# A mixture-of-experts gate as two fp32r matmuls with the tokens streaming, and VectorE's gate chain cut into parts

## What was changed

The gate's product is turned round. Its weights are padded to a 128x128 tile per round, in which every block of 32 columns holds the high part of the round's 4 expert columns, then their low part. They are built once, between the first two sequences of attention, and GpSimd copies the next round's tile to `wg_now` in unit 5. TensorE multiplies this tile with the 512 tokens of `cur_hi` and then of `cur_lo`, two fp32r matmuls into one bank. The logits then lie with experts on partitions; VectorE turns four 32x128 strips in 32x32 blocks and adds the high and low parts. Its chain is cut in six parts: part 0 (the turning) at the end of unit 3 or 7, parts 1 to 4 between the `low` operations of the next unit (4 or 0), part 5 behind that unit's `shares`. The tanh and `weights` move from that unit to the one after it. The order of the tokens in `cw_dram`'s rows follows the new layout.

```diff
@@ -318,7 +325,7 @@
-        GATE = 12
+        GATE = 14
         LAST = UNITS - 1
         def loops(eng, body):
...
@@ -372,7 +379,7 @@
             def spread(k, q):
                 sp.wait_ge(dve_gate, (q * ROWS + k) * GATE + GATE)
                 for g in range(TILES):
-                    sp.dma_start(cw_dram[k].rearrange("e (t g x) -> g t e x", g=TILES, x=32)[g],
+                    sp.dma_start(cw_dram[k].rearrange("e (g t x) -> g t e x", g=TILES, x=32)[g],
                                  cwT[k][32 * g:32 * g + TILES * E, :]).then_inc(cw_out, 16)
                 sp.wait_ge(cw_out, (q * ROWS + k) * (16 * TILES) + 16 * TILES)
                 for e in range(E):
...
@@ -554,13 +561,13 @@
             def gate(k, r, q):
                 if isinstance(q, int) and q == 0 and k == 0:
-                    pe.wait_ge(act_cur, 1)
+                    pe.wait_ge(dve_clo, 1)
                 else:
                     pe.wait_ge(pool_clo, q * ROWS + k)
-                for t in range(TILES):
-                    last = nc.tensor.matmul(ps[6][:, t * E:(t + 1) * E], cur[k][:, t * P:(t + 1) * P],
-                                            wg_sb[:, bass.ds(r * E, E)], start=True, stop=True)
-                last.then_inc(pe_gate, 1)
+                pe.wait_ge(pool_wg, q + 2)
+                after(pe, dve_gate, (q * ROWS + k - 1) * GATE + 1)
+                nc.tensor.matmul(ps[6][:, :], wg_now[:, :], cur_hi[k][:, :], start=True, stop=False)
+                nc.tensor.matmul(ps[6][:, :], wg_now[:, :], cur_lo[k][:, :], start=False, stop=True).then_inc(pe_gate, 1)
             def hidden(n, q):
                 k, e = divmod(n, E)
...
@@ -706,6 +713,13 @@
                 step(-1, s)
             for s in range(PAIRS):
                 step(0, s)
+            act.wait_ge(ld_ffn, 16 * (3 + TILES))
+            act.wait_ge(pool_wg, 1)
+            by_row = wg_sb[:, :].rearrange("p (r e) -> p r e", e=E)
+            wide = wg_all[:, :, :].rearrange("p r (a x) -> p r a x", x=32)
+            for a in range(TILES):
+                last = nc.scalar.copy(wide[:, :, a, 0:E], by_row)
+            last.then_inc(act_wg, 1)
             with act.Fori(1, B - 1) as b:
                 for s in range(PAIRS):
                     step(b, s)
...
@@ -727,7 +741,7 @@
                 nc.scalar.copy(hid_hi[n % 2][:, c, :], ps[c][:, :]).then_inc(act_hi, 1)
             def gate_tanh(n, q):
-                act.wait_ge(dve_gate, (q * ROWS + n // E) * GATE + 10)
+                act.wait_ge(dve_gate, (q * ROWS + n // E) * GATE + 12)
                 nc.scalar.activation(th[:, :, :], gap[:, :, :], ACT.Tanh).then_inc(act_tanh, 1)
             def load(k, pb):
...
@@ -743,11 +757,11 @@
                     gelu(n, q, 0)
                     gelu(n, q, 1)
                     high(n, q, 0)
+                    if n % E == 1:
+                        gate_tanh(n, q)
                     gelu(n, q, 2)
                     high(n, q, 1)
                     gelu(n, q, 3)
-                    if n % E == 0:
-                        gate_tanh(n, q)
                     high(n, q, 2)
                     high(n, q, 3)
                     if first and n == 2 and there(pb - 1):
...
@@ -908,6 +922,12 @@
             dve.wait_ge(ld_x[1], 16)
             for s in range(PAIRS):
                 step(0, s)
+            dve.wait_ge(act_wg, 1)
+            by_row = wg_sb[:, :].rearrange("p (r e) -> p r e", e=E)
+            wide = wg_all[:, :, :].rearrange("p r (a x) -> p r a x", x=32)
+            for a in range(TILES):
+                last = nc.vector.tensor_tensor(wide[:, :, a, E:2 * E], by_row, wide[:, :, a, 0:E].bitcast(F32), ALU.subtract)
+            last.then_inc(dve_wg, 1)
             with dve.Fori(1, B - 1) as b:
                 for s in range(PAIRS):
                     step(b, s)
...
@@ -916,34 +936,47 @@
             step(B, 0)
-            def gates(k, r, q):
+            def gates(k, r, q, part):
                 base = (q * ROWS + k) * GATE
                 by_j = logit[:, :, :].unsqueeze(2).to_broadcast([P, TILES, E, E])
                 by_e = logit[:, :, :].unsqueeze(3).to_broadcast([P, TILES, E, E])
-                dve.wait_ge(pe_gate, q * ROWS + k + 1)
-                nc.vector.tensor_tensor(logit[:, :, :], ps[6][:, 0:TILES * E].rearrange("p (t e) -> p t e", e=E),
-                                        bg_sb[:, bass.ds(r, 1), :, :].rearrange("p r t e -> p (r t) e"), ALU.add).then_inc(dve_gate, 1)
-                dve.wait_ge(dve_gate, base + 1)
-
-                nc.vector.tensor_tensor(gt[:, :, :, :], by_j, by_e, ALU.is_gt).then_inc(dve_gate, 1)
-                nc.vector.tensor_tensor(eq[:, :, :, :], by_j, by_e, ALU.is_equal).then_inc(dve_gate, 1)
-                dve.wait_ge(dve_gate, base + 3)
-                nc.vector.tensor_tensor(eq[:, :, :, :], eq[:, :, :, :],
-                                        earlier[:, :, :].unsqueeze(1).to_broadcast([P, TILES, E, E]), ALU.mult).then_inc(dve_gate, 1)
-                dve.wait_ge(dve_gate, base + 4)
-                nc.vector.tensor_tensor(gt[:, :, :, :], gt[:, :, :, :], eq[:, :, :, :], ALU.add).then_inc(dve_gate, 1)
-                dve.wait_ge(dve_gate, base + 5)
-                nc.vector.tensor_reduce(rank[:, :, :], gt[:, :, :, :], AX_X, ALU.add).then_inc(dve_gate, 1)
-                dve.wait_ge(dve_gate, base + 6)
-                nc.vector.tensor_scalar(chosen[:, :, :], rank[:, :, :], 2.0, 0.5, ALU.is_lt, ALU.mult).then_inc(dve_gate, 1)
-                dve.wait_ge(dve_gate, base + 7)
-                nc.vector.tensor_tensor(picked[:, :, :], logit[:, :, :], chosen[:, :, :], ALU.mult).then_inc(dve_gate, 1)
-                dve.wait_ge(dve_gate, base + 8)
-                nc.vector.tensor_reduce(pair_sum[:, :], picked[:, :, :], AX_X, ALU.add).then_inc(dve_gate, 1)
-                dve.wait_ge(dve_gate, base + 9)
-
-                nc.vector.scalar_tensor_tensor(out=gap[:, :, :], in0=pair_sum[:, :].unsqueeze(2).to_broadcast([P, TILES, E]),
-                                               scalar=-1.0, in1=logit[:, :, :], op0=ALU.mult, op1=ALU.add).then_inc(dve_gate, 1)
+                if part == 0:
+                    dve.wait_ge(pe_gate, q * ROWS + k + 1)
+                    for g in range(TILES):
+                        rows = slice(32 * g, 32 * g + 32)
+                        last = nc.vector.transpose(turned_logit[rows, :, :].rearrange("p t x -> p (t x)"), ps[6][rows, P * g:P * g + P])
+                    last.then_inc(dve_gate, 1)
+                if part == 1:
+                    dve.wait_ge(dve_gate, base + 1)
+                    nc.vector.tensor_tensor(logit[:, :, :], turned_logit[:, :, 0:E], turned_logit[:, :, E:2 * E], ALU.add).then_inc(dve_gate, 1)
+                if part == 2:
+                    dve.wait_ge(dve_gate, base + 2)
+                    nc.vector.tensor_tensor(logit[:, :, :], logit[:, :, :],
+                                            bg_sb[:, bass.ds(r, 1), :, :].rearrange("p r t e -> p (r t) e"), ALU.add).then_inc(dve_gate, 1)
+                    dve.wait_ge(dve_gate, base + 3)
+
+                    nc.vector.tensor_tensor(gt[:, :, :, :], by_j, by_e, ALU.is_gt).then_inc(dve_gate, 1)
+                    nc.vector.tensor_tensor(eq[:, :, :, :], by_j, by_e, ALU.is_equal).then_inc(dve_gate, 1)
+                if part == 3:
+                    dve.wait_ge(dve_gate, base + 5)
+                    nc.vector.tensor_tensor(eq[:, :, :, :], eq[:, :, :, :],
+                                            earlier[:, :, :].unsqueeze(1).to_broadcast([P, TILES, E, E]), ALU.mult).then_inc(dve_gate, 1)
+                    dve.wait_ge(dve_gate, base + 6)
+                    nc.vector.tensor_tensor(gt[:, :, :, :], gt[:, :, :, :], eq[:, :, :, :], ALU.add).then_inc(dve_gate, 1)
+                if part == 4:
+                    dve.wait_ge(dve_gate, base + 7)
+                    nc.vector.tensor_reduce(rank[:, :, :], gt[:, :, :, :], AX_X, ALU.add).then_inc(dve_gate, 1)
+                    dve.wait_ge(dve_gate, base + 8)
+                    nc.vector.tensor_scalar(chosen[:, :, :], rank[:, :, :], 2.0, 0.5, ALU.is_lt, ALU.mult).then_inc(dve_gate, 1)
+                if part == 5:
+                    dve.wait_ge(dve_gate, base + 9)
+                    nc.vector.tensor_tensor(picked[:, :, :], logit[:, :, :], chosen[:, :, :], ALU.mult).then_inc(dve_gate, 1)
+                    dve.wait_ge(dve_gate, base + 10)
+                    nc.vector.tensor_reduce(pair_sum[:, :], picked[:, :, :], AX_X, ALU.add).then_inc(dve_gate, 1)
+                    dve.wait_ge(dve_gate, base + 11)
+
+                    nc.vector.scalar_tensor_tensor(out=gap[:, :, :], in0=pair_sum[:, :].unsqueeze(2).to_broadcast([P, TILES, E]),
+                                                   scalar=-1.0, in1=logit[:, :, :], op0=ALU.mult, op1=ALU.add).then_inc(dve_gate, 1)
             def weights(n, q):
                 dve.wait_ge(act_tanh, q * ROWS + n // E + 1)
...
@@ -982,9 +1015,11 @@
```

(34 more changed lines are left out.)

## The computation

```python
# x: 8 sequences of 512 tokens with 128 features; R = 4 rounds, E = 4 experts, F = 512, top 2
h = _layernorm(x) * (1 + ca) + sa
x = x + ga * _L0_attn_ref(h, ...)          # 16 heads of 64, causal softmax
h = _layernorm(x) * (1 + cb) + sb
# the feed-forward part, on cur = h
for r in range(R):
    flat = cur.reshape(-1, h)
    logits = flat @ Wg[r] + bg[r]           # the gate: 128 features to 4 experts
    vals, idx = jax.lax.top_k(logits, TOPK)
    w = jax.nn.softmax(vals, axis=-1)
    cw = jnp.sum(jax.nn.one_hot(idx, E) * w[..., None], axis=1)
    hmid = jax.nn.gelu(jnp.einsum('nh,ehf->enf', flat, W1) + b1[:, None, :])
    y = jnp.einsum('enf,efh->enh', hmid, W2) + b2[:, None, :]
    cur = cur + jnp.einsum('ne,enh->nh', cw, y)
x = x + gb * cur
```

## Where the time went without the edit

| what | value |
|---|---|
| median of 3 runs | 1463.4 us (1462.62 to 1464.44) |
| profiled execution | 1461.95 us, span 1460.2 us |
| PE, PEld busy | 1410.8 us (97%), 1050.8 us (72%) |
| DVE, ACT, POOL busy | 1014.8 us (69%), 1057.2 us (72%), 650.8 us (45%) |
| granted TensorE clock, mean | 0.991 |
| chain that ended last | PE 80%, issue 8%, DVE 4%, POOL 4%, ACT 2% |
| POOL L1138, add of a share, 128x512 | 128 times, mean 1291 ns |
| ACT L731, tanh of the gate | mean 241 ns |

### Profiler output for the unedited kernel

The page is one execution under the profiler, slowest core; times in us unless marked ns, Lnnn a source line. Parts: engine busy times, 40 slices in busy tenths (PEclk is TensorE's granted clock), DMA queues, the critical chain, the costliest instruction groups (busy, mean ns, idle before and its releaser), DMA issues.

```text
span 1460.2 us, 27925 instructions
## 1 busy us (share of the span) xinstructions
PE 1410.8 (97%) x7566; PEld 1050.8 (72%) x7566; DVE 1014.8 (69%) x2770; ACT 1057.2 (72%) x2428; POOL 650.8 (45%) x875
## 2 busy tenths in 40 slices
PE   6999999999999999998899999999999999999997
PEld 4666666666666666665688887788878888788886
DVE  5767677676676758574677676667766676777766
ACT  5767676767676767674777877777777778778785
POOL 4566656665656565655432323232323323233232
PEclk9999999999999999999899999999999999999999
DMA  7000000000000000000010111111121101111011
GB/s 185 3 1 2 2 1 0 1 0 1 0 0 1 0 1 0 0 1 1 29 59 29 58 33 64 38 58 49 38 65 37 58 29 58 37 65 58 30 58 44
DMA packets 37923, 43.60 MB, mean 30 GB/s; under 512 B 13717, under 2 KB 19402, under 8 KB 37834
## 3 DMA queue, kind: packets, MB, share of 16 engines
q1 hardware_dynamic: 37690, 42.29, 9.2%
q10 hardware_dynamic: 144, 0.39, 0.1%
HBM read 40.31 MB, written 2.36 MB: 29 GB/s over the span
## 4 chain that ended last, share of the span: by engine, by line
PE 80%; issue 8%; DVE 4%; POOL 4%; ACT 2%; SPq 0%; DMA 0%; DVEq 0%; POOLq 0%; ACTq 0%
PE bank L489 10%; PE bank L458 10%; PE bank L474 9%; PE bank L591 7%; PE bank L576 7%; PE bank L578 6%; PE bank L577 6%; PE bank L593 6%; PE bank L592 6%; PE bank L405 4%; PE bank L403 4%; PE bank L404 4%; POOL cur L1138 2%; POOL prob L1074 1%; PE bank L561 1%
## 5 line engine op out<-in xcount | busy, mean ns | idle before, releaser
L959 DVE TENSOR_TENSOR hid_lo<-bank,hid_hi 128x512 fp32r<-128x512 f32 x512 | 340.3, 687 | 200.6 <-ACT hid_hi L727 192.5
L722 ACT ACTIVATE bank<-bank,biasT 128x512 f32<-128x512 f32 x512 | 342.6, 669 | 168.7 <-PE bank L578 165.9
L1138 POOL TENSOR_TENSOR cur<-cur,share 128x512 f32<-128x512 f32 x128 | 165.3, 1291 | 505.8 <-DVE share L967 505.7
L1074 POOL TENSOR_SCALAR prob<-prob,rinv 128x256 f32<-128x256 f32 (+3 forms) x512 | 263.5, 538 | 204.4 <-DVE rinv L806 203.7
L793 DVE CUSTOM_DVE_ANT_0 neg_s<-bank,mask 128x256 f32<-128x256 f32 (+3 forms) x512 | 231.2, 488 | 170.6 <-PE bank L458 133.2
L673 ACT ACTIVATE prob<-neg_s,negmax 128x256 f32<-128x256 f32 (+3 forms) x512 | 282.5, 554 | 40.0 <-DVE negmax L793 40.0
L727 ACT CAST hid_hi<-bank 128x512 fp32r<-128x512 f32 x512 | 294.5, 612 | 0.0
L576 PE MATMUL bank<-cur_hi,w_hi 128*128 128x512 f32 x512 | 203.4, 397 | 9.5 <-DVE hid_lo L959 7.7
L489 PEld LDWEIGHTS bank<-ident,prob 128*128 128x128 f32 x1280 | 137.7, 141 | 94.4 <-issue 63.7
L591 PE MATMUL bank<-hid_hi,w_hi 128*128 128x512 f32 x512 | 203.6, 398 | 1.3 <-DVE share L967 1.3
L577 PE MATMUL bank<-cur_lo,w_hi 128*128 128x512 f32 x512 | 202.0, 394 | 0.0
(11 more groups left out here) (124 smaller groups left out, 1936.8 us busy)
## 6 DMA issues: line engine op xcount, KB each, us to landing
cwb<-expert_weights SPq DMA_DIRECT2D x128, 256.0 KB, 3.8
expert_weights<-cwT SPq DMA_DIRECT2D x128, 2.0 KB
out_x<-x_sb SPq DMA_DIRECT2D x8, 256.0 KB, 2.3
w_raw<-in_L_ffn_W SPq DMA_DIRECT2D x1, 1024.0 KB, 12.4
prob<-in_L_attn_Q_w SPq DMA_DIRECT2D x1, 512.0 KB, 5.9
prob<-in_L_attn_K_w SPq DMA_DIRECT2D x1, 512.0 KB, 7.3
prob<-in_L_attn_V_w SPq DMA_DIRECT2D x1, 512.0 KB, 4.2
prob<-in_L_attn_O_w SPq DMA_DIRECT2D x1, 512.0 KB, 5.8
```

The source lines that it names most:

```text
L722: nc.scalar.activation(ps[c][:, :], ps[c][:, :], ACT.Gelu_apprx_tanh, bias=biasT[:, b1:b1 + 1]).then_inc(act_hid, 1)
L959: nc.vector.tensor_tensor(hid_lo[n % 2][:, c, :], ps[c][:, :], hid_hi[n % 2][:, c, :].bitcast(F32), ALU.subtract).then_inc(dve_lo, 1)
```

## Expected

The prediction took TensorE's matmuls to set the feed-forward stage's time. From 1463.4 us it took 14 us for cheaper gates, added 20 us of stalls and 1 us of set-up: 1470 us, range 1449 to 1483 us.

## Timing with the edit

The kernel now needs 0.72% less time.

The changed kernel takes 1453.2 us (median of 4 runs, 1451.72 to 1454.68) against 1463.9 us (median of 4), a ratio of 0.9928 with a 95% interval of 0.9911 to 0.9945: 10.7 us less. Its profiled execution took 1451.72 us, with a span of 1450.0 us and a mean granted TensorE clock of 0.994.

A forecast was written before the change was run, and what follows sets the result against it.

The forecast's parts named there:

- The gate's price: TensorE, feed-forward stage: a gate costs 0.90 us, two streamed fp32r matmuls 0.46 us; 0.44 us freed per gate, 14 us.
- The set-up: Extra set-up work for the new gate weights: eight small operations, costing at most 1 us.
- The hold by GpSimd's add: VectorE, right behind a share: GpSimd's 1.29 us add should hold the chain's last part, and the softmax's tanh waits.
- The size of the stall: TensorE behind each gate: a stall of 0.4 to 0.9 us, say 0.65 us, 20 us in 31 gates.
- The delay: ScalarE at the tanh: tanh done near 1112.1 where ScalarE would have gone on at about 1110.4, 1.7 us lost.
- The slack: ScalarE: 1.26 us of slack in a unit to absorb the late tanh, from 156.0 us in 124 waits.
- The term itself: TensorE's stall per gate: 1.7 us lost against 1.26 us of slack, put at 0.65 us.
- The later weights: Expert weights leave about 4 us later, which the share two units on should just bear.
- the way to the low side: Add does not hold the last part, tanh done near 1111.0, ScalarE's slack absorbs it: 1450 us; faster had chance 0.37.

## Review

### Why the prediction was wrong

The prediction was 1470 us, 1449 to 1483 us, with slower the likelier side (0.49 against 0.37 for faster). The kernel became faster, 1463.9 to 1453.2 us.

**The main cause of the measured outcome.** Three terms make it. The streamed fp32r gate costs TensorE 0.51 us in place of 0.95 us, 0.44 us for each of 31 gates: 13.8 us gained. Two waits of VectorE at the entry of the inner loop, 3.1 us each and ended by no instruction that the profile shows (issue waits), held TensorE up for 7.5 us before and for 1.3 us after, 6.2 us gained. The last operation of the ranking chain, `gap`, is held by GpSimd's add, and this costs 0.55 us a round, some 9 us lost. Together -11 us, measured -10.7 us. The halves were run apart: with the new product alone the kernel took 1467.4 us, with the parted chain alone 1464.1 us (both against 1463.2 us), with both 1453.2 us (against 1463.9 us). Neither half pays by itself. With the product alone each gate costs 0.51 us, but the whole chain, 3.8 us with its turning, leaves VectorE late for a TensorE that comes sooner, and the issue waits stay. With the parted chain alone the issue waits leave TensorE's path, and the held operation takes about as much back. With both, and the last operation freed by a pair sum that lies in PSUM, the kernel took 1441.1 us.

**The gate's price: right.** Said: 0.90 us before, 0.46 us after, 14 us in all. Measured: 0.95 us before, 0.51 us after, the same 0.44 us for a gate, 13.8 us for the 31 gates on TensorE's path.

**The set-up: right.** Said: at most 1 us. The first full unit behind attention starts at 720.65 us in place of 720.38 us; with the same set-up it started at 719.55 us in the run with the pair sum in PSUM, so 0.3 us is within the scatter.

**The hold by GpSimd's add: right in kind.** Said: the chain's last part, put right behind a share, is held by the add. `gap` went from 0.17 us to 1.11 us in the mean. With its pair sum in PSUM it took 0.17 us beside the same add, TensorE's stalls of 0.55 us a round were gone, and the time fell by 12 us, 9 us of it these stalls. This is what the Trainium skill says in SBUF — State Buffer, section "SBUF: two separate sides": the pair of ports that VectorE and GpSimd share is an exclusive lock, which a VectorE operation with two SBUF inputs needs against a GpSimd operation that reads SBUF, and whoever starts first keeps it for the whole instruction. The traces agree, with 1.16 us against 0.17 us for the same operation.

**The size of the stall: the first step that failed.** Said: tanh 1.7 us late against 1.26 us of slack, 0.65 us of stall for each gate, 20 us. Measured: 0.18 us behind one gate of a round and 0.37 us behind the other, about 9 us. The step went wrong in three places.

- The delay. I let the add hold all of the part. But its first operation starts before the add, and the second, with one SBUF input, takes 0.17 us, also at the 20 of 32 gates where it starts 0.04 us behind the add; only the third was held, and it ends with the add. ScalarE waited 0.96 to 1.16 us at the tanh, plus 0.12 us for the tanh itself: 1.1 to 1.3 us in place of 1.7 us.
- The slack. 1.26 us is a mean over ScalarE's waits, and the gate's own unit and the longest waits lift it. The two units behind the gate's had 0.86 and 0.96 us in the kernel before, and the changed kernel absorbed about as much: 1.08 us of delay gave 0.18 us of stall, 1.28 us gave 0.37 us.
- The term itself. 1.7 less 1.26 us is 0.44 us, 14 us for 31 gates, which would have given 1464 us; the step from there to 0.65 us had no row behind it.

ScalarE's timeline of the kernel before, with its waits in the gate's unit and in the two behind it:

```profile
1103.16 1.34 ACT L722 ACTIVATE bank<-bank,biasT 128x512 f32<-128x512 f32 x2 [1.93 <-PE bank L578]
1108.60 1.34 ACT L722 ACTIVATE bank<-bank,biasT 128x512 f32<-128x512 f32 x2 [0.86 <-PE bank L578]
1114.04 1.34 ACT L722 ACTIVATE bank<-bank,biasT 128x512 f32<-128x512 f32 x2 [0.96 <-PE bank L578]
```

Delay and slack were both read too long, and the two errors in part cancel. At this edge a stall grows as fast as the delay, so errors of 0.2 to 0.6 us in the terms were as large as the stall itself.

**What the sum left out: the second step.** The two issue waits stood in the waits of the kernel before (`DVE hid_lo L959 <- issue: 6.1, 2, 3.1`), and the sum took nothing for them, as only 6 us of VectorE's idle time. They were on TensorE's path. In front of both, VectorE had just run the whole chain of 3.3 us, so it was already late, and 3.1 us more cost TensorE 3.76 us each. With the parted chain alone they no longer reached TensorE, and with the new product and the chain whole they were there, at 3.04 to 3.07 us and 4.2 to 4.3 us for a round. Why the parted chain frees TensorE of them is in part argued: in the changed kernel VectorE idles for ScalarE at that place anyway, and the gap ahead of its first low part there is 1.19 us in place of the 0.66 us of an ordinary round.

**The later weights: right.** Said: the expert weights leave about 4 us later, and the share two units on bears it. The shares waited for them 0.4 us in all.

With 9 us for 20 us of stall the same sum gives 1459 us, already on the other side of 1463.4 us, and with 6 us gained for the issue waits 1453 us. The measured time lies within 1449 to 1483 us, but the way to the low side that the forecast named, an add that holds nothing, is not what happened: the hold was there, its stall was half the size, and the issue waits had no place in the sum.

### What to carry to other kernels

When a chain of small VectorE operations is placed behind one that releases GpSimd, look at each operation's operands: here one with two SBUF inputs that started behind the add was held until the add ended (1.1 us and more for 0.17 us), and one with an operand in PSUM was not. Moved ahead of the share, the operation was free, but the next one with two SBUF inputs was held for 0.97 us, the share came 0.6 us later, and the kernel took 1454.8 us, no gain. With the operand in PSUM the next one was held too, but only to 0.34 us in the mean, and no step of TensorE grew by it in an ordinary round. Before parting or lengthening a chain, list what waits on each side of it (here the low parts, the share that frees a bank, and the tanh), with the slack of each in the very unit where it will be used, not as a mean over the stage. A wait of a few microseconds on an engine "off the path" is on the path if it falls where that engine is already late; read the two or three unusual rounds of a loop beside the ordinary one.

### What the runs showed that I had not expected

- The issue wait of VectorE where the outer loop starts over is 3.1 us when it follows the whole chain (3.08 us before, 3.07 us with the new product alone). In the changed kernel, where the body ends with the four turns, the profile shows no issue wait there, only a gap of 1.19 us that ScalarE ends and one of 0.60 us in the middle of the next unit. What VectorE waits for there, and whether it is shorter or merely hidden, was not tried and stays open.
- A turn of a 32x128 strip took 0.31 us, four of them 1.28 us, against 0.17 us for the one operation that read the logits before.
- An add on GpSimd of 1.29 us holds a 16-column operation for as long as one of 64 columns: `gap` and the first compare both end with it.
